# Neighbourhood attention: key and query buffers that live through both images, a first load during the convolution, masks by DMA, three products

## The chip, the cores and the metric

The kernel runs on one core of a Trainium2 chip. The time is device microseconds (us) of one execution; before the change the median of three runs is 3182.85 us, from 3176.22 to 3191.7. The engines are TensorE (PE in the profile; its weight loads are PEld), VectorE (DVE), ScalarE (ACT), GpSimd (POOL) and SyncE (SP), which only issues transfers. A q behind an engine's name is its queue of instructions that do no arithmetic.

## The reference

Two images of 128 channels and 48 x 48 positions pass a network of three parts; the change touches the first.

1. Two group norms, then a 3x3 convolution to q, k and v (128 channels each: 8 heads of 16). q and k of a head are scaled to a fixed length. Each position attends, head by head, to the 7 x 7 positions around it (the window is pushed inwards at the border): the softmax of the 49 products of its q with their k weighs their v. A second 3x3 convolution follows, and the inputs are added.
2. A layer norm, and full attention over 512-token pieces of the 4608 tokens with 8 heads of 48 and a bias that depends on the distance, added to the tokens.
3. A layer norm, and a mixture of 8 experts of which each token takes the best two.

All of it is in float32. The kernel splits a float32 factor into a rounded part, hi, and the rest, lo, and multiplies the parts one by one.

## The kernel before

A stage is a block of one instruction stream per engine; the streams meet in a barrier at its end, and order within a stage comes from semaphores alone. For each image `conv_stage` (from line 293) and `near_stage` (from line 475) run one after the other.

`conv_stage` works on six bands of 8 image rows, 384 positions each. A prologue makes hi and lo of the normed image (ScalarE lines 348 and 357, VectorE line 398). Per band TensorE makes 27 products for each of v, q and k (line 431), ScalarE adds the bias and squares q and k (370, 373), TensorE sums the squares within a head (440), ScalarE takes the root (378), VectorE the reciprocal and the scaled value (407, 410), ScalarE and VectorE split this into hi and lo (382, 414), and SyncE stores the four results in the DRAM scratch `qk_store` (334). From the second band on TensorE, ScalarE and VectorE run a hardware loop. At the end SyncE waits until all stores have landed (line 337):

```
for c in range(NCH):
    sp.wait_ge(S.stored[c], 16 * 8 * (img + 1))
```

`near_stage` makes the attention of four heads (a quad) at a time, two quads per image, six bands of keys each. A score product (line 541) contracts 104 rows: four blocks of 16 dimensions, in which hi and lo of k meet hi and lo of q, and 40 rows of masks, which add a large negative number outside the window. The buffers `k_aug` and `q_aug` hold these 104 rows for all positions. SyncE loads the key blocks, GpSimd the query blocks (`stage`, line 502), each quad in three chunks of two bands, four transfers of 192 KB per chunk and side. Quad 1 overwrites a chunk of quad 0 when TensorE has passed it. The mask rows are fetched per image to `probs` (515, 516) and copied into the buffers by ScalarE and VectorE, once per head (613, 651). The first band's scores wait for chunk 0 and the masks, the second band's for chunk 1, the fourth's for chunk 2. ScalarE takes the exponentials from two score buffers in PSUM (636, 639, 640), so that the scores of a head wait for the exponentials of the head before the last. TensorE weighs v with them (553), ScalarE and VectorE split the sum (621, 658), TensorE gathers it (579), and VectorE divides (661, 663).

## Time and profile before

| | |
|---|---|
| median of three runs | 3182.85 us (3176.22 to 3191.7) |
| the profiled execution | 3195.6 us, span 3193.8 us |
| TensorE busy, granted clock | 2758.7 us (86%), 0.933 |
| VectorE, ScalarE, GpSimd busy | 2019.5, 1464.2, 278.2 us |
| moved by DMA | 71.75 MB, 22 GB/s over the span |

The profile is of one execution, and its times are from the start of the span. Busy leaves out waiting. The granted clock is TensorE's as a share of 2.4 GHz; 0.50 is 1.2 GHz. In a timeline a row is an instruction, or several alike in a row (x12), with the idle time of the engine just before it and what ended that.

### The profile page before, as it was taken

The page shows a single profiled execution, that of the slowest core. Times are in us where ns is not written, and L with a number is a line of the kernel's source. Part 1 is how long each engine was busy: PE and PEld are TensorE (multiplying, and loading weights), DVE is VectorE, ACT ScalarE, POOL GpSimd, SP SyncE. Part 2 cuts the span into 40 slices and gives each one's busy share as a digit, 9 for nine tenths or more (in the row PEclk, how much of TensorE's full clock was granted, in tenths as well). Part 3 has the DMA queues.
Part 4 walks back from the last instruction along what each step waited for, and adds up shares of the span by engine and source line. Part 5 has one row for each costly group of instructions (what it writes and reads, how often), then busy time and mean ns, then how long its engine had stood idle before and what let it go on. Part 6 is the DMA issues. An engine that isn't in the chain of part 4 may idle for free. (4 is left out here: it accounts for less than half of the span.)

```text
span 3193.8 us, 52156 instructions
## 1 busy us (share of the span) xinstructions
PE 2758.7 (86%) x16268; PEld 1866.3 (58%) x16268; DVE 2019.5 (63%) x3853; ACT 1464.2 (46%) x2357; POOL 278.2 (9%) x332
## 2 busy tenths in 40 slices
PE   6657936867999999999999999999999987999999
PEld 5646925743555555555555555455455466888888
DVE  4423424146766676676776777676677647777777
ACT  2244234142444444444444454444444445555555
POOL 0000010030000000000000000000000002111111
PEclk9867966976999999999999999999999977999999
DMA  2280163060000000000000000000000000000000
GB/s 78 58 108 3 50 98 42 11 208 19 3 11 13 12 5 11 12 5 11 13 3 11 13 3 11 14 11 5 11 11 1 1 1 3 3 5 5 5 5 6
DMA packets 112856, 71.75 MB, mean 22 GB/s; under 512 B 80129, under 2 KB 106561, under 8 KB 111849
## 3 DMA queue, kind: packets, MB, share of 16 engines
q1 hardware_dynamic: 110056, 59.14, 8.3%
q0 software_dynamic: 2304, 9.44, 2.3%
q8 instruction: 122, 2.00, 0.4%
q14 instruction: 86, 0.70, 0.2%
q10 hardware_dynamic: 288, 0.48, 0.0%
HBM read 47.67 MB, written 21.36 MB: 22 GB/s over the span
## 5 line engine op out<-in xcount | busy, mean ns | idle before, releaser
L1445 ACT ACTIVATE a_p<-a_s,a_bias_s 128x768 f32<-128x768 f32 (+1 forms) x912 | 743.3, 864 | 719.9 <-PE a_s L1329 478.4
L1514 DVE TENSOR_REDUCE a_tm<-a_m 128x6 f32<-128x768 f32 x864 | 826.5, 957 | 234.7 <-PE a_m L1313 221.1
L1339 PE MATMUL a_o<-a_p,a_v 128*64 128x384 f32 x3456 | 668.3, 503 | 0.3 <-ACT a_p L1445 0.3
L1313 PE MATMUL a_m<-a_k_hl,a_q_hh 64*128 64x384 f32 x1728 | 349.7, 401 | 126.4 <-DVE a_tm L1514 108.9
L1324 PE MATMUL a_s<-a_q_hh,a_k_hl 128*128 128x384 f32 x1728 | 414.7, 357 | 8.5 <-issue 7.3
L1313 PEld LDWEIGHTS a_m<-a_k_hl,a_q_hh 64*128 64x128 f32 x1728 | 164.8, 187 | 405.6 <-DVE a_tm L1514 393.2
L1339 PEld LDWEIGHTS a_o<-a_p,a_v 128*64 128x64 f32 x3456 | 206.3, 136 | 253.7 <-issue 242.3
L1324 PEld LDWEIGHTS a_s<-a_q_hh,a_k_hl 128*128 128x128 f32 x1728 | 290.9, 190 | 73.3 <-issue 59.2
L1329 PE MATMUL a_s<-a_q_lm,a_k_hl 64*128 64x384 f32 x1728 | 281.9, 395 | 0.0
L1294 POOL TENSOR_TENSOR tok<-tok,a_ho 128x384 f32<-128x384 f32 x96 | 96.3, 1003 | 1789.4 <-DVE a_ho L1551 1789.4
L1824 DVE SCALAR_TENSOR_TENSOR e_wf<-e_g_ps,e_b,e_wf 128x384 f32<-128x384 f32 x288 | 177.9, 618 | 112.1 <-ACT e_wf L1784 85.9
L1784 ACT ACTIVATE e_wf<-e_h_ps 128x384 f32<-128x384 f32 x288 | 141.6, 492 | 224.3 <-PE e_h_ps L1746 224.3
L1510 DVE TENSOR_TENSOR a_m<-a_m,a_bias_m 128x128 f32<-128x128 f32 (+2 forms) x640 | 130.0, 244 | 140.7 <-PE a_m L1313 136.0
L1830 DVE TENSOR_TENSOR e_alo<-e_wf,e_ahi 128x384 fp32r<-128x384 f32 x288 | 213.3, 741 | 0.0
L1329 PEld LDWEIGHTS a_s<-a_q_lm,a_k_hl 64*128 64x128 f32 x1728 | 133.4, 186 | 121.1 <-issue 121.1
L1483 DVE SCALAR_TENSOR_TENSOR a_s<-a_bias_s,a_s 128x155 f32<-128x155 f32 (+2 forms) x448 | 136.8, 359 | 61.2 <-PE a_s L1329 60.7
L541 PE MATMUL n_sc<-n_q,n_k 104*128 104x280 f32 (+3 forms) x352 | 74.4, 367 | 99.9 <-DMA n_k<-qk_store 91.7
L1791 ACT ACTIVATE e_ahi<-e_wf 128x384 fp32r<-128x384 f32 x288 | 148.8, 517 | 0.4 <-DVE e_wf L1824 0.4
L1869 POOL TENSOR_TENSOR t<-t,e_wf 128x384 f32 (+1 forms) x96 | 97.6, 1017 | 449.5 <-DVE e_wf L1838 449.5
L541 PEld LDWEIGHTS n_sc<-n_q,n_k 104*128 104x128 f32 x352 | 65.4, 259 | 112.0 <-DMA n_k<-qk_store 93.4
L1759 PE MATMUL e_z_ps<-e_ahi,e_whi 128*128 128x384 f32 x288 | 107.3, 372 | 25.3 <-DVE e_alo L1830 25.3
L1428 ACT ACTIVATE a_k_hl<-a_x,cst 128x384 fp32r<-128x384 f32 x96 | 55.8, 581 | 145.7 <-PE a_x L1306 145.7
(232 smaller groups left out, 4102.5 us busy)
## 6 DMA issues: line engine op xcount, KB each, us to landing
n_q<-qk_store POOLq DMA_DIRECT2D x48, 192.0 KB, 14.8
n_k<-qk_store SPq DMA_DIRECT2D x48, 192.0 KB, 15.6
v_store<-v_sb SPq DMA_DIRECT2D x6, 1152.0 KB, 5.2
a_v<-v_store SPq DMA_DIRECT2D x16, 432.0 KB, 4.1
e_wf<-w SPq DMA_DIRECT2D x3, 1536.0 KB, 9.8
a_q_lm<-max_store SPq DMA_DIRECT2D x192, 1.5 KB
t<-x SPq DMA_DIRECT2D x2, 1152.0 KB, 8.0
qk_store<-c_k_hi SPq DMA_DIRECT2D x12, 192.0 KB, 1.9
```

What stands on the lines that cost most here:

```text
L541: mm = pe.matmul(sc[:, s % 2, bank, at:at + n * (end - col)], k_aug[:, s, tile * TILE:(tile + 1) * TILE], q[:, row:row + n, col:end], star ...
L1313: mm = pe.matmul(m_ps[:, k, 0:BAND], q_hh[b][rows(k), tile(qt)], every_other(k_hl[b], k, group), start=True, stop=True)
L1324: pe.matmul(s_ps[:, 2 * (g % 2) + k, 0:BAND], k_hl[a][:, tile(2 * j + k)], q_hh[a][:, chunk(c)], start=True, stop=False)
L1329: mm = pe.matmul(s_ps[:, 2 * (g % 2) + k, 0:BAND], k_hl[a][rows(k), tile(2 * j + k)], q_lm[a][rows(k), chunk(c)], start=False, stop=True)
L1339: mm = pe.matmul(o_ps[k * HALF:(k + 1) * HALF, 0, 0:BAND], vh[a][:, 2 * j + k, :], probs[:, 2 * ring(a, g) + k, :], start=(j == 0), stop=( ...
L1445: ins = act.activation(probs[:, 2 * ring(a, g) + first:2 * ring(a, g) + last, :], s_ps[:, 2 * (g % 2) + first:2 * (g % 2) + last, 0:BAND], ...
L1483: dve.scalar_tensor_tensor(sc, bias_s[a][:, u0:u0 + near[1] - near[0]], bias_s[a][:, side:side + 1], sc, ALU.subtract, ALU.add).then_inc(s ...
L1514: dve.tensor_reduce(to, m_ps[:, :, 0:BAND].rearrange("p b (t x) -> p b t x", x=TILE), AX.X, ALU.max).then_inc(s["max_read"], 1)
L1784: act.activation(silu[:, i % 2, :], h_ps[:, i % 2, 0:BAND], ACT.Silu).then_inc(s["silu"], 1)
L1791: act.activation(a_hi[:, i % A_RING, :], a_f[:, i % A_RING, :], ACT.Copy).then_inc(s["hi"], 1)
L1824: dve.scalar_tensor_tensor(a_f[:, i % A_RING, :], g_ps[:, i % 2, 0:BAND], b3_sb[:, i:i + 1], silu[:, i % 2, :], ALU.add, ALU.mult).then_in ...
L1830: dve.tensor_tensor(a_lo[:, i % A_RING, :], a_f[:, i % A_RING, :], a_hi[:, i % A_RING, :].bitcast(F32), ALU.subtract).then_inc(s["lo"], 1)
```

## The change

- `k_aug` and `q_aug` are made once, outside the loop over the images. To fit, the convolution's results q and k, hi and lo, and its normed input shrink from the whole image to two bands, with waits before a half is used again; the weights in float32 lie in the buffer of the attention's output, and the root in that of the square. ScalarE's and VectorE's loops over bands are written out.
- The transfers of quad 0 are issued in `conv_stage`. After every second band SyncE waits until the stores of both bands have landed, and loads that chunk of k. GpSimd does the same for q. The wait for all stores at the end goes.
- The masks go to a DRAM scratch, `mask_store`, and from there to all heads' mask rows, by GpSimd's DMA in the first convolution and once for both images.
- Three blocks of 16 rows for four: the product of lo with lo is left out, and a score contracts 88 rows. A chunk takes three transfers per side.

```diff
-AUG = 4 * D0 + ROWCLS + COLCLS
+PARTS = ((0, 1, 0), (0, 0, 1))
+MASK_ROW = 3 * D0
+AUG = MASK_ROW + ROWCLS + COLCLS
...
+                k_aug = sb("n_k", [AUG, QUAD, TOK], F32R, qkv_ctx)
+                q_aug = sb("n_q", [AUG, QUAD, TOK], F32R, qkv_ctx)
...
-        self.stored = [sem(f"c_stored{c}") for c in range(NCH)]
+        self.stored = [sem(f"c_stored{b}") for b in range(BANDS)]
+
+
+def load_heads(eng, S, qk_store, aug, which, quad, ch):
+
+    tokens = slice(ch * CHUNK, (ch + 1) * CHUNK)
+    for r, part in enumerate(PARTS[which]):
+        heads = qk_store[which, part, quad * QUAD * D0:(quad + 1) * QUAD * D0, tokens]
+        eng.dma_start(aug[which][r * D0:(r + 1) * D0, :, tokens].bitcast(F32),
+                      heads.rearrange("(s d) n -> d s n", d=D0)).then_inc(S.staged[which][ch], 16)
...
-        qk = {n: sb(f"c_{n}{img}", [P, TOK], F32R, ctx) for n in ("q_hi", "q_lo", "k_hi", "k_lo")}
-        w_f = sb(f"cw_f{img}", [P, TAPS, 3 * P], F32, ctx) if img == 0 else None
-        h_f = sb(f"ch_f{img}", [P, TOK], F32, ctx)
+        qk = {n: sb(f"c_{n}{img}", [P, 2, BAND], F32R, ctx) for n in ("q_hi", "q_lo", "k_hi", "k_lo")}
+        w_f = o[:, :, :].rearrange("p i n -> p (i n)")[:, 0:TAPS * 3 * P].rearrange("p (t c) -> p t c", t=TAPS)
+        h_f = sb(f"ch_f{img}", [P, 2, BAND], F32, ctx)
...
+        for b in "qk":
+            tmp["root" + b] = tmp["square" + b]
...
-                        sp.dma_start(qk_store[i, j, :, band_cols(n)], qk[f"{b}_{part}"][:, band_cols(n)].bitcast(F32))\
-                          .then_inc(S.stored[n * BAND // CHUNK], 16)
-            for c in range(NCH):
-                sp.wait_ge(S.stored[c], 16 * 8 * (img + 1))
+                        sp.dma_start(qk_store[i, j, :, band_cols(n)], qk[f"{b}_{part}"][:, n % 2, :].bitcast(F32))\
+                          .then_inc(S.stored[n], 16)
+                if n % 2:
+                    for of in (n - 1, n):
+                        sp.wait_ge(S.stored[of], 16 * 4 * (img + 1))
+                    load_heads(sp, NS, qk_store, aug, 0, 0, n // 2)
...
+            if img == 0:
+                for which, mask in enumerate(masks):
+                    pool.dma_start(mask_store[which], mask).then_inc(NS.mask_in, 16)
+                pool.wait_ge(NS.mask_in, 32)
+                for which in range(2):
+                    for s in range(QUAD):
+                        pool.dma_start(aug[which][MASK_ROW:AUG, s, :].bitcast(F32), mask_store[which]).then_inc(NS.masked, 16)
+            for ch in range(NCH):
+                for of in (2 * ch, 2 * ch + 1):
+                    pool.wait_ge(S.stored[of], 16 * 4 * (img + 1))
+                load_heads(pool, NS, qk_store, aug, 1, 0, ch)
...
+                if b >= 2:
+                    act.wait_ge(S.h_lo, done + img + b - 1)
...
-                    act.wait_ge(S.ssq[b], done + n)
+                    act.wait_ge(S.recip[b], done + n)
                     act.activation(order(tmp["square" + b][:, :]), src, ACT.Square,
...
+                    if n >= 2:
+                        act.wait_ge(S.stored[n - 2], 16 * 4 * (img + 1))
...
-            one_band(0)
-            with act.Fori(1, BANDS) as n:
+            for n in range(BANDS):
                 one_band(n)
...
-            sp.dma_start(mask_f[mask_rows, 0:TOK], kmask).then_inc(S.mask_in[0], 16)
-            sp.dma_start(mask_f[mask_rows, TOK:2 * TOK], qmask).then_inc(S.mask_in[1], 16)
-            stage(sp, 0)
+            load_next(sp, 0)
...
-                if gq == q0 and kb == 0:
-                    pe.wait_ge(S.masked[0], QUAD * img + s + 1)
-                    pe.wait_ge(S.masked[1], QUAD * img + s + 1)
+                if unit == 0:
+                    pe.wait_ge(S.masked, 16 * 2 * QUAD)
...
-            act.wait_ge(S.mask_in[0], 16 * (img + 1))
-            for s in range(QUAD):
-                act.activation(k_aug[mask_rows, s, :], mask_f[mask_rows, 0:TOK], ACT.Copy).then_inc(S.masked[0], 1)
```

`load_next` is the part of `stage` that is left in the attention: for quad 1 it waits as before until TensorE has passed a chunk, then calls `load_heads`.

## Rows read from the trace of the kernel before

**Rows 1.** the page: TensorE and the DMA engines in 40 slices

```profile
PE   6657936867999999999999999999999987999999
...
DMA  2280163060000000000000000000000000000000
```

**Rows 2.** by stage: us; busy PE, PEld, DVE, ACT, POOL; clock, DMA share, GB/s

```profile
32.40:148.80 116.40, 102.23 (x528) 95.69 (x528) 49.03 (x46) 30.73 (x59) 0.00 (x0) 0.96 0.11 41
148.80:188.20 39.40, 3.44 (x12) 2.79 (x12) 5.17 (x4) 13.14 (x13) 6.26 (x12) 0.50 0.97 132
188.20:291.00 102.80, 74.06 (x980) 60.62 (x980) 43.91 (x36) 45.90 (x68) 6.06 (x12) 0.72 0.36 49
...
415.00:456.00 41.00, 3.53 (x13) 2.87 (x13) 5.17 (x4) 13.14 (x13) 6.04 (x12) 0.50 0.96 127
```

**Rows 3.** timeline, image 0: start, duration, engine, line, tiles, [idle before]

```profile
146.22 0.46 SPq L334 DMA_DIRECT2D qk_store<-c_q_lo  x1
148.82 0.37 SPq L515 DMA_DIRECT2D n_p<-kmask  x1
...
149.38 6.26 POOL L510 DMA_DIRECT2D n_q<-qk_store  x12 [121.22 <-POOLq L298]
...
173.42 1.62 PE L541 MATMUL n_sc<-n_q,n_k 104*128 104x220 f32 x6 [35.81 <-DMA n_k<-qk_store]
...
188.21 2.15 PE L541 MATMUL n_sc<-n_q,n_k 104*128 104x280 f32 x8 [9.46 <-DMA n_k<-qk_store]
```

**Rows 4.** timeline, image 1, the same points

```profile
412.87 0.46 SPq L334 DMA_DIRECT2D qk_store<-c_q_lo  x1
...
442.75 1.62 PE L541 MATMUL n_sc<-n_q,n_k 104*128 104x220 f32 x6 [38.58 <-DMA n_k<-qk_store]
...
455.91 2.16 PE L541 MATMUL n_sc<-n_q,n_k 104*128 104x280 f32 x8 [7.83 <-DMA n_k<-qk_store]
```

**Rows 5.** TensorE's waits in attention, image 0: total us, times, longest

```profile
PE n_nd L579 <- DVE n_olo L658: 21.8, 12, 3.8
```

**Rows 6.** SyncE's waits at the end of the convolution, image 0

```profile
SPq L337 <- DMA qk_store<-c_q_lo: 1.7, 1, 1.7
```

**Rows 7.** timeline of ScalarE, first band's third head

```profile
178.46 0.44 ACT L640 ACTIVATE n_p<-n_sc,hscale 128x220 f32<-128x220 f32 x1
```

**Rows 8.** DMA engines' busy tenths, 40 slices of 0.375 us from 200

```profile
DMA  0000005999899879999699998999969995930000
```

**Rows 9.** timeline of TensorE in attention, both images

```profile
194.44 2.16 PE L541 MATMUL n_sc<-n_q,n_k 104*128 104x280 f32 x8 [0.18 <-ACT n_p L636]
...
203.70 1.35 PE L541 MATMUL n_sc<-n_q,n_k 104*128 104x280 f32 x8
...
232.28 1.41 PE L541 MATMUL n_sc<-n_q,n_k 104*128 104x242 f32 x5 [2.69 <-issue]
...
269.31 1.44 PE L541 MATMUL n_sc<-n_q,n_k 104*128 104x220 f32 x6
...
461.93 1.63 PE L541 MATMUL n_sc<-n_q,n_k 104*128 104x280 f32 x8 [0.59 <-ACT n_p L636]
...
468.72 1.14 PE L541 MATMUL n_sc<-n_q,n_k 104*128 104x280 f32 x8
```

**Rows 10.** the page's groups: the score products

```profile
L541 PE MATMUL n_sc<-n_q,n_k 104*128 104x280 f32 (+3 forms) x352 | 74.4, 367 | 99.9 <-DMA n_k<-qk_store 91.7
```

**Rows 11.** timeline, image 0: two bands' stores, a square, a hi

```profile
127.76 0.32 SPq L334 DMA_DIRECT2D qk_store<-c_k_hi  x1
...
130.82 0.57 ACT L373 ACTIVATE c_square_q<-c_acc_q,par 128x384 f32<-128x384 f32 x1
...
140.48 0.52 ACT L382 ACTIVATE c_q_hi<-c_normed_q 128x384 f32 x1 [2.25 <-DVE c_normed_q L410]
...
144.88 0.32 SPq L334 DMA_DIRECT2D qk_store<-c_k_hi  x1
```

**Rows 12.** the keys' tile: us from issue to landing

```profile
DMA to landing us min/median/max: 3.5/15.6/38.1
```

More of the change, by code:

```diff
@@ L413, in one_band @@
                     dve.wait_ge(S.hi[b], done + n + 1)
-                    dve.tensor_tensor(qk[b + "_lo"][:, bass.ds(n * BAND, BAND)], tmp["normed" + b][:, :],
-                                      qk[b + "_hi"][:, bass.ds(n * BAND, BAND)].bitcast(F32),
+                    if n >= 2:
+                        dve.wait_ge(S.stored[n - 2], 16 * 4 * (img + 1))
+                    dve.tensor_tensor(qk[b + "_lo"][:, n % 2, :], tmp["normed" + b][:, :],
+                                      qk[b + "_hi"][:, n % 2, :].bitcast(F32),
                                       ALU.subtract).then_inc(S.lo[b], 1)
-            one_band(0)
-            with dve.Fori(1, BANDS) as n:
+            for n in range(BANDS):
                 one_band(n)
@@ L492, in near_stage, with load_next @@
         block = ctx.enter_context(nc.Block())
-        mask_rows = slice(4 * D0, AUG)
-        mask_f = probs[:, :, :].rearrange("p a b -> p (a b)")
-        aug = (k_aug, q_aug)
-        def stage(eng, which):
-            parts = (0, 1, 0, 1) if which == 0 else (0, 0, 1, 1)
-            for quad in range(QUADS):
-                for ch in range(NCH):
-                    if quad:
-                        last = min(2 * ch + 2, BANDS - 1)
-                        eng.wait_ge(S.scores, ((q0 + quad - 1) * BANDS + last) * QUAD + QUAD)
-                    tokens = slice(ch * CHUNK, (ch + 1) * CHUNK)
-                    for r, part in enumerate(parts):
-                        heads = qk_store[which, part, quad * QUAD * D0:(quad + 1) * QUAD * D0, tokens]
-                        eng.dma_start(aug[which][r * D0:(r + 1) * D0, :, tokens].bitcast(F32),
-                                      heads.rearrange("(s d) n -> d s n", d=D0)).then_inc(S.staged[which][ch], 16)
+        def load_next(eng, which):
+            for quad in range(1, QUADS):
+                for ch in range(NCH):
+                    last = min(2 * ch + 2, BANDS - 1)
+                    eng.wait_ge(S.scores, ((q0 + quad - 1) * BANDS + last) * QUAD + QUAD)
+                    load_heads(eng, S, qk_store, (k_aug, q_aug), which, quad, ch)
         @block.sync
         def _(sp):
-            sp.dma_start(mask_f[mask_rows, 0:TOK], kmask).then_inc(S.mask_in[0], 16)
-            sp.dma_start(mask_f[mask_rows, TOK:2 * TOK], qmask).then_inc(S.mask_in[1], 16)
-            stage(sp, 0)
+            load_next(sp, 0)
         @block.gpsimd
         def _(pool):
-            stage(pool, 1)
+            load_next(pool, 1)
         def band_at(g):
@@ L588, in _ @@
                     for which in range(2):
[L589 removed]
+                        pe.wait_ge(S.staged[which][ch], 16 * len(PARTS[which]) * (gq + 1))
                 for s in range(QUAD):
@@ L648, in _ @@
         def _(dve):
-            dve.wait_ge(S.mask_in[1], 16 * (img + 1))
-            for s in range(QUAD):
-                dve.tensor_copy(q_aug[mask_rows, s, :], mask_f[mask_rows, TOK:2 * TOK]).then_inc(S.masked[1], 1)
             for quad in range(QUADS):
```

30 lines of the change are left out of this document (13 added, 17 removed).

## The prediction

> **What bounds the kernel now.** I read the views from the outside in. First the page's slices of 80 us [rows 1]: TensorE is at 9 tenths from the eleventh slice on, but ragged before it, and where the DMA digit is 8 and 6 (third and sixth slice) TensorE's is 5 and 3. Then the table by stage [rows 2]: in the 39.4 us from 148.8 and the 41.0 us from 415, where the neighbourhood attention of either image starts, TensorE works 3.4 and 3.5 us while the DMA engines are busy 97 and 96% of the time. In these two stretches transfers bound. In the convolution ahead TensorE is busy 102.2 of 116.4 us and DMA 11%, so transfers have room there. In the rest of the attention TensorE is busy 74 of 102.8 us and DMA 36%.
>
> The timeline shows how the stretch is made up [rows 3]. The convolution's last store is issued at 146.22, the attention's first transfer at 148.82, and the first score runs at 173.42, after 35.81 us of waiting for a transfer; the second band's scores start at 188.21, after another 9.46 us. In image 1 the same points are 412.87 for the store, 442.75 and 455.91, with waits of 38.58 and 7.83 us [rows 4]. The next largest wait of TensorE in this stage, 21.8 us in twelve pieces, is for the split of the output on VectorE [rows 5]: that one the change doesn't touch.
>
> **The change part by part, in the profiled execution (3195.6 us; span 3193.8).**
>
> *First wait.* The loads of chunks 0 and 1 (bands 0 to 3) now go out during the convolution, after its second and fourth band. Chunk 2 needs the last band, so SyncE and GpSimd issue it last: three transfers of k, three of q, behind the wait for the stores. The stores have landed when SyncE's 1.7 us wait ends [rows 6]: 146.22 + 0.46 + 1.7 = 148.4. SyncE then needs 3 x 0.46 = 1.4 us, at the price of a store's issue, and GpSimd 3 x 0.52 = 1.55, from 6.26 us for twelve [rows 3]. The barrier behind costs what it costs now, 148.82 - 148.4 = 0.4. So attention starts at 148.4 + 1.55 + 0.4 = 150.4 instead of 173.42: 23.0 us less. Image 1: 412.87 + 0.46 + 1.7 = 415.0, start at 417.0 instead of 442.75: 25.7 us less.
>
> *Second wait.* Chunk 1 has then been there for tens of us. What is late next for the second band's first scores is the score buffer, free when ScalarE has taken the exponentials of the third head, at 178.46 + 0.44 = 178.9 [rows 7]; with 0.1 of hand-over 179.0 instead of 188.21: 9.2 us less. In image 1, at the same 5.6 us behind the first score, 448.3 instead of 455.91: 7.6 us less.
>
> *Third chunk.* Its six transfers are in flight as the stage starts. Eight of the same size were served in 11.1 us (30 slices of 0.375 us with activity) [rows 8]; six then take 8.3 and are in by about 159 and 426. Their first reader is the fourth band. From the first score to the second band are 5.6 us, from there to the fourth band 203.70 - 188.21 = 15.5, in image 1 468.72 - 455.91 = 12.8 [rows 3, 4, 9]. It is read at 171 and 435, with 12 and 9 us to spare: no new wait.
>
> *Masks.* The two loads from the mask inputs, four ScalarE copies and four VectorE copies per image go. All of it lies under the transfer wait, so I count nothing for it. In their place GpSimd moves 2 x 360 KB from DRAM to DRAM and 8 x 360 KB on chip, once, in the first convolution: 3.7 MB, at 1.57 MB in 11.1 us some 26 us [rows 8]. GpSimd does nothing else between its memsets and the third band, and TensorE reads no mask before the attention. Zero; if all of it stood in the way, 26 us.
>
> *Three products of 16 rows.* A quad's load falls from 24 transfers to 18. Quad 1's loads are waited for in neither image, so nothing. The scores contract 88 rows for 104: at the most 16/104 of 74.4 us on TensorE in both images [rows 10], 11 us, at the least nothing. I take nothing, since what sets the pace there is the chain through VectorE [rows 5].
>
> *Small rings in the convolution.* ScalarE's square of q now waits for the reciprocal of the band before. That precedes the band's stores in VectorE's order, and they are issued from 127.76, before the square at 130.82 [rows 11]: at least 3 us of slack. The two-slot rings for hi and lo wait for a store issued two bands earlier (rival 3). The wait of the prologue falls on ScalarE, ahead of bands that TensorE reads later. The loops of ScalarE and VectorE are written out: nothing on the path, since TensorE sets the pace and keeps its loop.
>
> *TensorE's clock.* It is granted 0.50 (1.2 GHz) when the attention starts, after idle time, and 0.72 on average over the rest [rows 2]. It will still start after some 13 us without a product. Ten bands from the second on take 269.31 - 188.21 = 81.1 us, 8.1 each; a band at 2.4 GHz takes 468.72 - 461.93 = 6.8, one at 1.2 GHz 203.70 - 194.44 = 9.3 [rows 3, 9]. If the pattern moved wholly to either level, that is 13 us less or 12 more per image. I take zero, as the start is cold in both kernels, and keep most of these ends for the range.
>
> *Code.* One wait of 2.69 us, at 232.28 in the second quad's first band, has no releaser [rows 9]. I count neither its loss nor a new one. The Trainium skill, "Runtime: NRT & Kernel Launch", section "Instruction fetch mechanics", says that a sequencer fetches its next 16 KiB of instructions over a DMA queue while it runs the current ones. By that rule the start of the stage, which now meets six transfers and fresh code at once, could stall once per image at the price of that row, and the sum would be 5.4 us higher.
>
> *Sum.* 23.0 + 9.2 + 25.7 + 7.6 = 65.5 us: 3195.6 - 65.5 = 3130.1. The profiled execution is 12.7 us (0.4%) above the median of 3182.85; a gain made of waits is carried over in us: **3117**.
>
> **Rivals.**
> 1. *The third chunk isn't hidden.* The barrier behind the convolution could hold until the six transfers have landed, or the fourth band could wait for them. Each image then loses up to 8.3 + 2 us: 3117 + 21 = **3138**. For it: SyncE and GpSimd leave the block with transfers in flight, which they don't now. Against: the wait for the stores is written out, at line 337, which a barrier that waited for transfers would make needless.
> 2. *The convolution pays for the loads.* The bursts and the masks cost TensorE about what they saved: 65 us, 5.4 us in each of twelve bands. For it: they fall into a stage in which TensorE is 88% busy. Against: that stage moves its stores now and TensorE still has only 14 us without work in it. It ends near **3178**, no measurable change.
> 3. *The rings make the stores the bound.* The hi of band n+2 must find band n's store landed. It comes 2 x 17.1 - 4.4 = 29.8 us after that store's issue (stores of successive bands at 127.76 and 144.88, hi at 140.48) [rows 11]. Stores now land in about 2 us. But transfers of the same 192 KB took up to 38.1 us [rows 12] when 39.4 us x 132 GB/s = 5.2 MB stood in the queues [rows 2], and masks, loads and stores now share them. Each us over 29.8 costs 4 bands x 2 images x 1 us. At 38.1 the whole gain is gone, from 40 us on the kernel is measurably slower, at 42 us it loses 98 - 65 = 33 us: **3215**. Against: a pair of bands takes 34 us and its six loads 8.3, so the queues empty between bursts. The Trainium skill, "DMA: Bandwidth & Descriptors", section "Issuing engines are not separate DMA queues", has the transfers of all issuing engines interleave on the same 16 engines; by that rule this rival would come about.
>
> **How the numbers follow.** Forecast 0.72; rival 1 0.14; rival 2 0.06; rival 3 0.04; and 0.04 for a gain some 25 us larger (clock wholly at 2.4 GHz, the code wait gone, 88 rows cheaper). Faster: 0.72 + 0.14 + 0.04 = 0.90; same 0.06; slower 0.04. Half a per cent, 16 us, is about what a measurement of this kernel can tell from no change. The range is 3117 less 23 (most of the clock's lower end in both images) and, on the other side, rival 1 with 7 us more for a part of the clock's upper end: 3094 to 3145. Rivals 2 and 3 and the larger gain lie outside it.
>
> **What would show it.** First scores about 2 us after the last store has landed, in both images, and the second band's 5.6 us later. TensorE waits for no transfer in either attention stage. The convolution of image 0 takes 116 us from its first product to the attention plus the 1.6 of the last issues, with the DMA digits raised after every second band. The attention from the second band on takes 101 to 103 us. The prediction is wrong if a score waits for a transfer or for code, if the convolution grows by more than 3 us beyond that, or if the granted clock in the attention moves far from 0.72.

## The result

The changed kernel takes 3157.04 us, the median of four runs (3155.55 to 3159.98), against 3182.34 for the kernel before, measured beside it (3176.22 to 3191.7). The ratio is 0.9910, with a 95% interval of 0.9893 to 0.9928. It is faster, by 25 us where 65 were forecast, and lies outside the range of 3094 to 3145.

| | before | after |
|---|---|---|
| the profiled execution, span | 3195.6, 3193.8 us | 3159.98, 3157.8 us |
| TensorE busy, granted clock | 2758.7 us, 0.933 | 2772.6 us, 0.935 |
| VectorE, ScalarE, GpSimd busy | 2019.5, 1464.2, 278.2 us | 2009.4, 1449.3, 277.4 us |
| moved by DMA | 71.75 MB | 69.15 MB |

The page of the changed kernel, in 40 slices of 79 us: TensorE, the granted clock, and the DMA engines. They answer to [rows 1].

```profile
PE   6777877859999999999999999899999978999999
...
PEclk9867967869999999999999999999999968999999
DMA  3430340240000000000000000000000000000000
```

The slices of TensorE that were 5 and 3, the third and the sixth, are both 7 now, and the DMA's bursts are 4 at the most. The order of work has moved as the change says. What didn't come is seen where the neighbourhood attention starts. The timeline of image 0 in the changed kernel, from the convolution's last store to the scores of the first and the second band (compare [rows 3]):

```profile
145.60 0.45 SPq L350 DMA_DIRECT2D qk_store<-c_q_lo  x1
147.77 1.26 SPq L301 DMA_DIRECT2D n_k<-qk_store  x3
148.26 1.52 POOL L301 DMA_DIRECT2D n_q<-qk_store  x3 [32.69 <-DMA qk_store<-c_q_lo]
...
160.04 1.59 PE L556 MATMUL n_sc<-n_q,n_k 88*128 88x220 f32 x6 [22.81 <-ACTq L625]
...
164.29 2.12 PE L556 MATMUL n_sc<-n_q,n_k 88*128 88x280 f32 x8 [0.30 <-ACT n_p L649]
```

The same points of image 1 (compare [rows 4]):

```profile
390.82 0.45 SPq L350 DMA_DIRECT2D qk_store<-c_q_lo  x1
...
393.50 1.52 POOL L301 DMA_DIRECT2D n_q<-qk_store  x3 [32.34 <-DMA qk_store<-c_q_lo]
...
405.39 1.59 PE L556 MATMUL n_sc<-n_q,n_k 88*128 88x220 f32 x6 [22.86 <-PEq L312]
...
409.68 2.12 PE L556 MATMUL n_sc<-n_q,n_k 88*128 88x280 f32 x8 [0.30 <-ACT n_p L649]
```

The last store is issued at 145.60, its issue ends at 146.05, SyncE and GpSimd send the third chunk behind it, and GpSimd's issue ends at 149.78. The first score runs at 160.04. In the 10.26 us between, no transfer is issued, and the timeline is empty until 159.81, when ScalarE loads a table. The releaser named there is ScalarE's queue at line 625, its first entry in the new block, in image 1 TensorE's at line 312, the convolution's block: a block boundary, no data. From the first score to the second band are 4.25 and 4.29 us, with no wait for a transfer.

By stages, in the changed kernel: us; busy PE, PEld, DVE, ACT, POOL; granted clock, DMA share, GB/s. The lines are the convolution of image 0, the gap behind it up to the first score and up to the second band, and the attention of image 0 and image 1 from the second band on (compare [rows 2]):

```profile
32.40:147.80 115.40, 101.84 (x528) 95.33 (x528) 48.94 (x46) 30.59 (x59) 7.04 (x14) 0.96 0.36 87
147.80:160.00 12.20, 0.00 (x0) 0.00 (x0) 0.00 (x0) 0.18 (x1) 1.52 (x3) 0.50 0.69 97
147.80:164.29 16.49, 3.44 (x12) 2.81 (x13) 0.00 (x0) 4.26 (x8) 1.52 (x3) 0.50 0.51 72
164.29:270.03 105.74, 79.14 (x980) 64.91 (x980) 43.91 (x36) 46.73 (x71) 4.57 (x10) 0.68 0.25 35
409.68:515.47 105.79, 79.26 (x980) 64.60 (x980) 43.91 (x36) 46.72 (x70) 4.55 (x9) 0.68 0.26 35
```

The stretch of 39.4 us up to the second band is now 16.5, and 12.2 of it are without a product of TensorE. The convolution carries the loads (DMA share 0.36 for 0.11) at the same cost. But each attention stage takes 105.7 to 105.8 us, at a granted clock of 0.68, where [rows 2] have 102.8 at 0.72 for image 0 (image 1 of before took 101.4).

### The profile page after: what moved, and what is told of

Its sections match the earlier page's. It is cut to its first block and busy times, and to the rows that moved or that the text cites. A ratio compares the mean times of both kernels' runs of the same rounds, so it can differ in the third digit from the quotient of the medians.

```text
span 3157.8 us, 51909 instructions
## 1 busy us (share of the span) xinstructions
PE 2772.6 (88%) x16268; PEld 1876.4 (59%) x16268; DVE 2009.4 (64%) x3845; ACT 1449.3 (46%) x2349; POOL 277.4 (9%) x330
## 2 busy tenths in 40 slices
DMA packets 111682, 69.15 MB, mean 22 GB/s; under 512 B 79928, under 2 KB 106360, under 8 KB 110496
## 5 line engine op out<-in xcount | busy, mean ns | idle before, releaser
L1875 POOL TENSOR_TENSOR t<-t,e_wf 128x384 f32 (+1 forms) x96 | 97.7, 1018 | 450.0 <-DVE e_wf L1844 450.0
L556 PE MATMUL n_sc<-n_q,n_k 88*128 88x280 f32 (+3 forms) x352 | 77.2, 378 | 48.6 <-PEq L312 22.9
L1543 DVE TENSOR_TENSOR a_k_hl<-a_x,a_k_hl 64x256 fp32r<-64x256 f32 x192 | 68.2, 355 | 62.5 <-ACT a_k_hl L1434 60.2
```

## What the experiments were to tell apart

Two questions came from this, and a third from the rest of the kernel, which takes 2642.3 us from the second image's last neighbourhood row to the end, 5.8 more than before.

1. What holds the block boundary for 10 us: GpSimd's transfers alone until they have landed (theory 1), or any transfer in flight, or the data?
2. Why is the clock lower: the number of contracted rows, 88 for 104 (theory 2), or the new order of work, with a shorter pause ahead of it?
3. Are there waits for code, and do they move with the positions of instructions?

In the results, "start" is the time from the end of the last store's issue to the first score, and "stage" the time from the second band's first score to the next stage's first row, each as image 0 / image 1. Ratios are to the kernel before, measured beside each kernel; medians of different rows are better compared by them.

| kernel | median us | ratio, interval | start us | stage us | clock |
|---|---|---|---|---|---|
| before, first profile | 3182.34 | 1 | 26.7 / 29.4 | 103.0 / 101.4 | .72 / .72 |
| before, once more | 3184.15 | 0.9997 [0.9982, 1.0011] | 26.1 / 27.1 | 96.9 / 99.5 | .78 / .74 |
| after | 3157.04 | 0.9910 [0.9893, 0.9928] | 14.0 / 14.1 | 105.7 / 105.8 | .68 / .68 |
| q's last chunk in the next block | 3132.08 | 0.9826 [0.9809, 0.9844] | 3.7 / 3.6 | 105.8 / 102.7 | .68 / .70 |
| k's last chunk in the next block | 3146.95 | 0.9873 [0.9855, 0.9890] | 10.5 / 10.3 | 106.8 / 99.8 | .66 / .72 |
| q's last chunk by SyncE | 3131.63 | 0.9822 [0.9801, 0.9844] | 5.1 / 5.0 | 101.3 / 104.6 | .70 / .68 |
| after with four products | 3154.55 | 0.9906 [0.9888, 0.9924] | 17.8 / 16.6 | 98.2 / 99.9 | .78 / .76 |
| four products, q in the next block | 3126.57 | 0.9808 [0.9791, 0.9825] | 4.2 / 4.0 | 97.7 / 98.7 | .80 / .74 |
| q in the next block, zeros to 104 rows | 3118.32 | 0.9776 [0.9759, 0.9794] | 3.7 / 3.6 | 99.7 / 96.0 | .72 / .77 |
| q in the next block, zeros to 128 rows | 3111.03 | 0.9758 [0.9742, 0.9774] | 3.7 / 3.6 | 92.9 / 92.9 | .81 / .81 |
| q in the next block, waits put back | 3130.85 | 0.9813 [0.9794, 0.9832] | 3.7 / 3.7 | 105.9 / 105.8 | .68 / .68 |
| zeros to 128 rows and waits put back | 3107.02 | 0.9743 [0.9720, 0.9767] | 3.7 / 3.7 | 92.5 / 92.2 | .81 / .83 |
| before with three products | 3176.63 | 0.9974 [0.9957, 0.9991] | 23.8 / 24.0 | 100.1 / 106.8 | .72 / .66 |
| before, zeros to 128 rows | 3174.86 | 0.9964 [0.9949, 0.9979] | 25.6 / 25.0 | 93.7 / 91.0 | .83 / .82 |

## What holds the block boundary

**q's last chunk in the next block.** GpSimd issues the three transfers of chunk 2 first thing in the attention's block, instead of last in the convolution's.

```diff
-            for ch in range(NCH):
+            for ch in range(NCH - 1):
                 for of in (2 * ch, 2 * ch + 1):
                     pool.wait_ge(S.stored[of], 16 * 4 * (img + 1))
                 load_heads(pool, NS, qk_store, aug, 1, 0, ch)
...
         @block.gpsimd
         def _(pool):
+            load_heads(pool, S, qk_store, (k_aug, q_aug), 1, 0, NCH - 1)
             load_next(pool, 1)
```

> Chunk 2 of q is issued by GpSimd as the first thing in the attention's block and no longer at the end of the convolution's; k stays. Theory 1 (the barrier at the end of the convolution holds until GpSimd's transfers have landed): first score some 8 to 10 us sooner in both images, 12 us behind the last store's issue becomes about 4, time 3157 - 18 = 3139 us. Theory 2 (it holds until all transfers, SyncE's too, have landed): 3 to 4 us sooner per image, since k alone lands sooner than k and q together, 3150 us. Theory 3 (the wait is for code or for something else): first score stays where it is, 3157 us.

Measured: 3132.08 us, 25 us less than the changed kernel. The timeline of this kernel, image 0:

```profile
147.17 1.26 SPq L301 DMA_DIRECT2D n_k<-qk_store  x3
...
149.13 1.59 PE L557 MATMUL n_sc<-n_q,n_k 88*128 88x220 f32 x6 [12.51 <-ACTq L626]
149.31 1.52 POOL L301 DMA_DIRECT2D n_q<-qk_store  x3 [34.44 <-POOLq L312]
...
153.38 2.12 PE L557 MATMUL n_sc<-n_q,n_k 88*128 88x280 f32 x8 [0.29 <-ACT n_p L650]
```

SyncE's three transfers of k are issued in the old block at 147.17, and the first score runs at 149.13, before they can have landed (their tile shows 3.6 to 6.1 us from issue to landing). So SyncE's transfers don't hold the boundary. The start is 3.7 and 3.6 us behind the last store; the prediction had 3.72 and 3.67, though by another sum (see below). q's chunk, sent 1.7 us later behind the last store than in the changed kernel, makes nobody wait.

**k's last chunk in the next block**, the counterpart: q's stays in the convolution, k's goes.

```diff
-                    load_heads(sp, NS, qk_store, aug, 0, 0, n // 2)
+                    if n < BANDS - 1:
+                        load_heads(sp, NS, qk_store, aug, 0, 0, n // 2)
...
         @block.sync
         def _(sp):
+            load_heads(sp, S, qk_store, (k_aug, q_aug), 0, 0, NCH - 1)
             load_next(sp, 0)
```

> Chunk 2 of k is issued by SyncE as the first thing in the attention's block; q stays at the end of the convolution's. Theory 1 (GpSimd's transfers alone hold the barrier): first score 2 to 4 us sooner than in the changed kernel, as q then has the engines to itself, 3150 us. Theory 2 (all transfers hold it): the same 2 to 4 us, so this run alone does not tell the two apart, but with the run that moves q it does: that one gains 8 to 10 us per image by theory 1 only. Theory 3: no change, 3157 us.

Measured: 3146.95 us. The timeline, image 0:

```profile
148.42 1.52 POOL L301 DMA_DIRECT2D n_q<-qk_store  x3 [32.77 <-DMA qk_store<-c_q_lo]
156.31 1.25 SPq L301 DMA_DIRECT2D n_k<-qk_store  x3
...
156.65 1.59 PE L558 MATMUL n_sc<-n_q,n_k 88*128 88x220 f32 x6 [19.27 <-ACTq L627]
```

GpSimd's issue ends at 149.94, and the boundary falls at about 156.3, when SyncE sends its first row of the new block. q's three transfers have the DMA engines for themselves here and land 4.0 to 5.8 us after issue; in the changed kernel they share them with k's:

```profile
L301 POOL DMA_DIRECT2D n_q<-qk_store x3: 512/512/512, 148.3 to 149.3; - x3
...
DMA to landing us min/median/max: 6.8/8.6/9.4
```

(the tile of q around the boundary of the changed kernel: rows of that tile by engine, and us from issue to landing). Last issue plus longest landing is 149.4 + 5.8 = 155.2 here and 149.3 + 9.4 = 158.7 there; the first scores run at 156.65 and 160.04, 1.4 us behind in both. The boundary moves with the landing of GpSimd's transfers.

**q's last chunk by SyncE.** All six transfers stay in the convolution's block, but SyncE issues them.

```diff
                     load_heads(sp, NS, qk_store, aug, 0, 0, n // 2)
+                    if n == BANDS - 1:
+                        load_heads(sp, NS, qk_store, aug, 1, 0, n // 2, NS.q_last)
```

(GpSimd leaves that chunk out, and TensorE waits for it on a semaphore of its own.)

> The changed kernel with the three transfers of q's last chunk of the first quad issued by SyncE behind k's three, inside the convolution's block, instead of by GpSimd. No transfer leaves the block: six are still in flight when it ends. Theory 1 (the end of the block waits for GpSimd's transfers to have landed, not for SyncE's): the first score starts 3.6 to 5 us behind the last store landed, as with q's chunk issued in the next block, and the median lies at 3130 to 3136. Rival (any transfer of that chunk holds the block, or q's data does, whoever issues it): the start stays at 10 to 14 us and the median at 3147 to 3157.

Measured: 3131.63 us, as with q in the next block. Its timeline, image 0, and then the tile of q around it:

```profile
147.32 1.26 SPq L301 DMA_DIRECT2D n_k<-qk_store  x3
148.62 1.36 SPq L301 DMA_DIRECT2D n_q<-qk_store  x3
...
150.68 1.59 PE L559 MATMUL n_sc<-n_q,n_k 88*128 88x220 f32 x6 [13.90 <-ACTq L631]
```

```profile
L301 SPq DMA_DIRECT2D n_q<-qk_store x3: 426/426/427, 148.6 to 149.6; - x3
...
DMA to landing us min/median/max: 7.4/8.5/9.3
```

The last of the six is issued by 149.98 and the first score runs at 150.68, though q's transfers take 7.4 to 9.3 us to land. Six transfers in flight hold nothing when SyncE sent them. What held the block was neither the chunk nor its bytes, but that GpSimd had sent three of them. The trace's row of a GpSimd transfer doesn't show this: it is 1.52 us long for three. The Trainium skill, "Perfetto Trace Analysis", section "DMA Instruction — SWDGE (GPSIMD)", says that the profiler's end of such a transfer is the end of writing its descriptors, not of moving the data. The runs agree: 1.52 us of row against 6.8 to 9.4 us to landing.

The end of the block shows it too. There each engine's queue runs an instruction named DRAIN; these are SyncE's and GpSimd's at line 312 in the changed kernel (count: shortest / median / longest ns, start in us):

```profile
L312 SPq DRAIN  x1: 122/122/122, 149.1 to 149.1; - x1
L312 POOLq DRAIN  x1: 10372/10372/10372, 149.1 to 149.1; - x1
```

SyncE's takes 0.12 us with three transfers in flight. GpSimd's takes 10.37 us and ends at 159.5, 0.8 us after the last of its transfers has landed, at 158.7. It takes 6.78 us with q's three alone and 13.70 with four products, where it ends 0.8 and 1.0 us after GpSimd's last landing. With q's chunk in the next block or sent by SyncE it is over at 124.6 and 124.8 in image 0, behind the second chunk and long before the end of the convolution. The kernel before has the same two rows where GpSimd and SyncE reach the end of image 0's attention, with quad 1's transfers in flight from both until 242.9 and 242.8 us (last issue plus longest landing):

```profile
L482 POOLq DRAIN  x1: 19499/19499/19499, 224.4 to 224.4; - x1
L482 SPq DRAIN  x1: 122/122/122, 224.6 to 224.6; - x1
```

GpSimd's lasts 19.5 us, to 243.9, and SyncE's 0.12. There it cost nothing, since the attention goes on until 291 us.

## Why the clock is lower

**The kernel before, once more.** Nothing is edited; it gives a second profile.

> The kernel before, as a run of its own, for a second profile of it. Theory A (the part of the kernel behind the neighbourhood attention takes as long in both kernels, and its 2636.8 us in the first profile of before against 2642.6 us of after is scatter between executions): its rest here lies anywhere from 2615 to 2645 us, and the ratio is 1.000 within 0.4%. Theory B (the change made the rest slower, by the 10 to 15 us that the profiled gain of 41.8 us exceeds the timed one of 25.3): the rest is near 2625 us here, as the median of before would have it, and layer 0 ends at 557 as in the first profile.

Measured: 3184.15 us, and a profiled execution of 3179.46, 16.1 us shorter than the first. Its attention stages by the same view as above:

```profile
185.71:282.57 96.86, 68.36 (x980) 55.63 (x980) 43.92 (x36) 45.83 (x69) 6.11 (x13) 0.78 0.38 52
443.35:542.85 99.50, 72.35 (x980) 59.23 (x980) 43.93 (x36) 45.89 (x68) 6.10 (x12) 0.74 0.37 51
```

and image 1 of the first profile of before:

```profile
455.91:557.31 101.40, 73.28 (x980) 60.39 (x980) 43.92 (x36) 45.91 (x68) 6.07 (x12) 0.72 0.37 51
```

VectorE's and ScalarE's busy times agree to 0.1 us; TensorE's is 68.4 and 72.4 us against 74.1 and 73.3. So one kernel's stage time varies by 6 us with the granted clock, and a single profile isn't enough to size a change of it. The rest of the kernel takes 2634.8 us here for 2636.5, so it is not where the two profiles differ: theory B is out.

**The changed kernel with four products**, the last part of the change undone alone: 104 rows.

```diff
-PARTS = ((0, 1, 0), (0, 0, 1))
-MASK_ROW = 3 * D0
+PARTS = ((0, 1, 0, 1), (0, 0, 1, 1))
+MASK_ROW = 4 * D0
```

> The changed kernel with four blocks of 16 rows as before (104 rows, lo with lo too), all else as changed. Theory 4 (88 rows for 104 let the granted clock in the attention fall, 0.68 for 0.72, which costs 2.8 and 4.4 us): the clock in the attention goes back to 0.72, the attention from the second band on takes 102 us again in place of 105.5, against 2 x 3 us more for the third chunk's eight transfers at the barrier: 3156 us. Rival (the clock's pattern follows when the stage starts, not the rows): the clock stays at 0.68 and the run is 6 us slower, 3163 us.

Measured: 3154.55 us. Its stages:

```profile
167.10:265.28 98.18, 68.39 (x980) 56.09 (x980) 43.93 (x36) 46.63 (x70) 6.11 (x13) 0.78 0.35 49
407.62:507.47 99.85, 70.74 (x980) 58.60 (x980) 43.92 (x36) 46.69 (x70) 6.09 (x12) 0.76 0.35 49
```

They are 7.6 and 5.9 us shorter than in the changed kernel. The start is 3.8 and 2.5 us later, since GpSimd has four transfers for three to land, and so the medians differ by only 2.5 us, which their intervals don't tell apart. Two effects of this part of the change had largely cancelled in the total. **With q's last chunk in the next block too**, the first of them goes:

> Four products (lo with lo too, 104 rows) and q's last chunk in the attention's block. Both effects found so far are taken from separate runs and should add: first score some 4 us behind the end of the last store's issue, clock 0.76 to 0.78, second band to end 98 to 100 us, 3132 - 11 = 3121 us. Rival (the longer load of the third chunk, eight transfers with q's four issued later, is now waited for by the fourth band): a wait for a transfer of a few us in each image, 3127 us.

Measured: 3126.57 us, 5.5 less than the same kernel with three products, though the two intervals overlap. The median is the rival's 3127, but not for its reason: no score waits for a transfer in either stage, and two waits of 4.39 and 1.88 us have no releaser (see the waits for code). The stages are 97.7 and 98.7 us. By these stages fewer rows bought nothing on TensorE and cost clock.

**Rows of zeros.** If the rows matter and not the products, zeros must do it. Three products, q's chunk in the next block, and 16 or 40 rows of zeros behind the masks, written once by GpSimd in the first convolution (7.8 us per buffer with 128 rows) ahead of the masks.

```diff
-AUG = MASK_ROW + ROWCLS + COLCLS
+AUG = 128
+MASK_END = MASK_ROW + ROWCLS + COLCLS
...
+                pool.wait_ge(S.zeroed, 3)
+                for i, buf in enumerate(aug):
+                    pool.memset(buf[64:AUG, :, :].bitcast(F32), 0.0).then_inc(NS.padded, 1)
+                    pool.wait_ge(NS.padded, i + 1)
```

> With q's last chunk in the attention's block, three products, but the score products contract 104 rows: 16 rows of zeros, written once by GpSimd, are added in both buffers. Transfers stay as they are. Theory 4a (what lifts the granted clock from 0.68 to 0.77 in the run with four products is the number of rows that TensorE contracts): clock 0.72 to 0.78 in the attention, second band to end 98 to 102 us per image, 3132 - 10 = 3122 us. Theory 4b (it is the contents of the rows, or the longer transfers, not their number): clock 0.68 to 0.70, 103 to 106 us, 3132 us.

> The same with zeros up to 128 rows. Theory 4a: the clock rises further, 0.8 or more, second band to end 95 to 99 us, 3132 - 16 = 3116 us. Theory 4b: 0.68 to 0.70 and 3132 us.

Measured: 3118.32 us with 104 rows and 3111.03 with 128, against 3132.08 with 88; the intervals of 104 and 128 rows overlap, that of 88 lies clear of both. The stages, first at 104 rows, then at 128:

```profile
153.95:253.62 99.67, 73.21 (x980) 59.92 (x980) 43.92 (x36) 46.63 (x70) 4.57 (x10) 0.72 0.29 41
382.79:478.79 96.00, 68.45 (x980) 56.48 (x980) 43.93 (x36) 46.61 (x70) 4.56 (x9) 0.77 0.31 42
```

```profile
154.00:246.90 92.90, 64.57 (x980) 53.60 (x980) 43.93 (x36) 46.60 (x70) 4.59 (x10) 0.81 0.32 44
376.24:469.13 92.89, 65.17 (x980) 53.59 (x980) 43.93 (x36) 46.56 (x70) 4.57 (x9) 0.81 0.33 44
```

The number of products, their columns and the work of VectorE and ScalarE are the same in all three; TensorE's busy time falls from 79.2 and 76.3 us to 73.2 and 68.5, and to 64.6 and 65.2, as the granted clock rises.

**The same on the kernel before**, once with three products alone, where the masks go to the front rows, and once with its four products and 24 rows of zeros.

```diff
-AUG = 4 * D0 + ROWCLS + COLCLS
+MASKS = ROWCLS + COLCLS
+AUG = MASKS + 3 * D0
...
-        mask_rows = slice(4 * D0, AUG)
+        mask_rows = slice(0, MASKS)
...
-            parts = (0, 1, 0, 1) if which == 0 else (0, 0, 1, 1)
+            parts = (0, 1, 0) if which == 0 else (0, 0, 1)
```

> The kernel before with three products alone: 88 rows instead of 104 (the mask rows moved to rows 0 to 39), 36 transfers of k and q each instead of 48, everything else as before. Theory 2 (fewer rows, lower granted clock): from the second band to the end each neighbourhood stage takes 103 to 107 us at a clock of 0.66 to 0.70, against 97 to 103 at 0.72 to 0.78, while the wait ahead of the first score gets 2 to 6 us shorter because three quarters of the bytes are moved: median 3172 to 3190, no gain from the fewer bytes. Rival (the lower clock of the changed kernel comes from the buffers, the order or the missing pause, not from the rows): stages at 97 to 103 us, clock 0.72 to 0.78, and the median 3170 to 3178.

Measured: 3176.63 us, which lies in both expected ranges. The stages:

```profile
178.97:279.11 100.14, 72.97 (x980) 60.52 (x980) 43.91 (x36) 45.98 (x68) 4.57 (x10) 0.72 0.26 37
435.23:542.01 106.78, 80.65 (x980) 66.35 (x980) 43.92 (x36) 45.95 (x68) 4.55 (x9) 0.66 0.25 36
```

Image 0 is in the rival's range (100.1 us, 0.72) and image 1 in theory 2's (106.8, 0.66). By itself this run decides nothing. The start is 2 to 5 us earlier and the second band comes 10.0 and 10.1 us behind the first score, for 14.8 and 13.2 in [rows 3, 4], so fewer bytes did help where transfers bound.

```diff
+MASKS = ROWCLS + COLCLS
+AUG = 128
...
+            dve.memset(k_aug[96:AUG, :, :].bitcast(F32), 0.0).then_inc(S.padded[0], 1)
...
+            pool.memset(q_aug[96:AUG, :, :].bitcast(F32), 0.0).then_inc(S.padded[1], 1)
```

> The kernel before with its four products kept and 24 rows of zeros added in both buffers, 128 rows instead of 104 (mask rows moved to rows 0 to 39, products to 40 to 103, zeros written to rows 96 to 127 ahead of the transfers by VectorE for k and by GpSimd for q). The zeros put 4 to 10 us ahead of the transfers of each image. Theory 2 (the granted clock follows the number of rows, in any kernel): from the second band to the end each neighbourhood stage takes 92 to 95 us at a clock of 0.79 to 0.83, so 5 to 10 us less per image than before, and the median lies at 3165 to 3195. Rival (zero rows raise the clock only with the buffers and the order of the changed kernel): both stages at 97 to 103 us, clock 0.72 to 0.78, and the median at 3190 to 3205.

Measured: 3174.86 us, faster than before although each image's loads start behind the zeros. The stages:

```profile
187.41:281.06 93.65, 62.45 (x980) 51.09 (x980) 43.92 (x36) 45.80 (x68) 6.08 (x13) 0.83 0.45 60
442.78:533.73 90.95, 64.18 (x980) 52.66 (x980) 43.92 (x36) 45.84 (x68) 6.07 (x12) 0.82 0.44 63
```

93.7 and 91.0 us at 0.83 and 0.82: the rows do it in the old order too, with the long pause ahead of the stage. So neither the order nor the pause is the reason.

Over all profiles, the stage takes 104.3 us on average at 88 rows (99.8 to 106.8, twelve stages), 99.1 at 104 (96.0 to 103.0, ten) and 92.5 at 128 (91.0 to 93.7, six). How the products come to be slower is seen in the tile of the scores (count: shortest / median / longest ns), for the changed kernel, for the second profile of before, and for before with 128 rows:

```profile
L556 PE MATMUL n_sc<-n_q,n_k x352: 239/376/602, 160.0 to 498.3; 88*128 88x280 f32 x64, 88*128 88x154 f32 x64, 88*128 88x220 f32 x32, 88*128 88x242 f32 x16
```

```profile
L541 PE MATMUL n_sc<-n_q,n_k x352: 239/329/603, 171.9 to 525.6; 104*128 104x280 f32 x64, 104*128 104x154 f32 x64, 104*128 104x220 f32 x32, 104*128 104x242 f32 x16
```

```profile
L546 PE MATMUL n_sc<-n_q,n_k x352: 242/298/602, 170.9 to 517.0; 128*128 128x280 f32 x64, 128*128 128x154 f32 x64, 128*128 128x220 f32 x32, 128*128 128x242 f32 x16
```

Shortest and longest are the same for 88, 104 and 128 rows, 239 to 242 and 602 to 603 ns: at either level of the clock a product costs what its columns cost. What changes is how many run at the upper level of 2.4 GHz. In these three the median falls from 376 to 329 and 298 ns, but two other kernels with 128 rows have 329 too; the mean of all 352, over all profiles, is 375 to 380 ns at 88 rows, 349 to 367 at 104 and 335 to 343 at 128. The Trainium skill, "TensorE: Matmul & The Clock Gate", section "LDWEIGHTS (loading the stationary operand)", says that a weight load's time depends on its columns and not on the rows it fills. The trace agrees: the weight loads of the scores take 186 ns at the shortest and 338 at the longest with 88, 104 and 128 rows, and the equal ends above say the same of the products. That rule would make 88 rows free, and what it leaves to the clock is the 5 us per image.

## Waits for code

**The two waits put back.** TensorE's stream in the changed kernel is shorter, as the waits for the masks fall from two per head of the first band, in both images, to one in all. Here they are back, with q's chunk in the next block.

```diff
-                if unit == 0:
+                if gq == q0 and kb == 0:
                     pe.wait_ge(S.masked, 16 * 2 * QUAD)
+                    pe.wait_ge(S.mask_in, 32)
```

> Three products, q's last chunk in the attention's block, and TensorE's two waits ahead of each first-band score back in place, on counts that have long been reached: only the number of TensorE's instructions ahead of the full attention changes, back to that of before. Theory 5 (the full attention takes 1890.5 us in four runs of changed kernels against 1886.7 and 1883.3 of before because code is fetched at another place: one of its three unexplained waits of TensorE is 5.0 to 5.7 us, where it was 2.4): that wait is 2.4 us again, the full attention takes 1884 to 1888 us, 3132 - 3 = 3129 us. Rival (it is scatter between executions, or where scratch tensors lie in DRAM): the wait stays at 5 us, 1890 us, 3132 us.

Measured: 3130.85 us against 3132.08, which their intervals don't tell apart. The trace does. TensorE's timeline in the full attention, 1321 to 1325 us after its first load, in the second profile of before, in the changed kernel, and in this one:

```profile
2009.89 0.96 PE L1324 MATMUL a_s<-a_q_hh,a_k_hl 128*128 128x384 f32 x4 [2.50 <-issue]
```

```profile
1986.86 1.44 PE L1330 MATMUL a_s<-a_q_hh,a_k_hl 128*128 128x384 f32 x4 [5.00 <-issue]
```

```profile
1962.66 0.96 PE L1332 MATMUL a_s<-a_q_hh,a_k_hl 128*128 128x384 f32 x4 [2.10 <-issue]
```

No releaser is seen for this wait; it is 2.50 us in before, 5.00 in the changed kernel and 4.8 to 5.7 in seven of its variants, and 2.10 with the waits back. Only instructions far ahead of it differ. So it hangs on where the instructions stand, and some 2.5 us of the 5.8 that the rest of the kernel got longer are this.

What it waits for shows among the DMA packets of the kind instruction. In the second profile of before one of 16,384 bytes runs from 2006.76 to 2008.12, and the wait ends at 2009.89; with the waits back one runs from 1959.93 to 1960.89, and the wait ends at 1962.66. In the changed kernel the wait goes on past the packet of 1981.27 to 1982.41 and ends at 1986.86, behind a second one, of 1984.56 to 1985.51. It is so in all 14 profiles: the six short waits end 1.8 to 1.9 us after one packet, the eight long ones 1.3 to 1.4 us after a further one. So the rows show them as waits for code.

**Zeros to 128 rows and the waits put back**, both together:

> The kernel with q's last chunk in the next block and zero rows up to 128, with TensorE's two waits per head of the first band put back, that is the instruction positions nearer to those of before. If the longer fetch wait near 1325 us of the full attention is a matter of position it falls from 4.8 to 2.1 to 2.5 us and the full attention from 1890.7 to about 1887: median 3107 to 3111. If not, 3111 and the wait at 5. The clock in the two neighbourhood stages stays at about 0.81.

Measured: 3107.02 us, the lowest median of all; the wait is 2.52 us. Its interval overlaps that of the kernel without the waits (3111.03), so that step isn't measured apart. Against both kernels shown here it is faster: 0.9743 [0.9720, 0.9767] of before, where the change has 0.9910.

In the neighbourhood attention the wait of 2.69 us in [rows 9] is gone. All five profiles of kernels with four products have one at that place, the first band of quad 1 of image 0, of 1.1 to 4.7 us; in nine with three products none is over 0.24. With four products and q in the next block:

```profile
193.11 0.99 PE L557 MATMUL n_sc<-n_q,n_k 104*128 104x220 f32 x4 [4.39 <-issue]
```

There quad 1's loads are eight transfers per chunk, not six. The wait ends 1.6 to 1.7 us after a packet of instructions in all five. That packet starts 1.7 to 4.2 us after quad 1's first score, and in the nine with three products between 1.3 us before it and 0.5 us after. The run above and the one with zeros to 104 rows give TensorE the same number of instructions; in the latter the packet starts 0.4 us after the first score instead of 4.0, and there is no wait. That the transfers in flight delay the packet is the reading that fits; these two runs differ in their zeros too.

## Why the prediction was wrong, step by step

The forecast for the profiled execution was 3130.1 us, and it took 3159.98, 29.9 more. By terms:

| term | forecast | measured | miss |
|---|---|---|---|
| start, image 0 | 3.72 | 13.99 | +10.3 |
| start, image 1 | 3.67 | 14.12 | +10.4 |
| first score to second band, both | 11.2 | 8.5 | -2.6 |
| stage from the second band, both | 204.4 (as before) | 211.5 | +7.2 |
| convolutions | as before | | -1.5 |
| the rest of the kernel | as before | | +5.8 |
| outside the span | 1.8 | 2.2 | +0.4 |

The remaining 9.8 us of the miss of 40 are the base (and 0.3 is rounding, as in the terms, which add up to 30.0): the profiled execution of before was 12.7 us above the median, that of after 2.9.

- **What bounds the kernel** was read rightly: the two stretches in which TensorE worked 3.4 us of 40 are 16.5 and 16.7 us now. (TensorE's digits are not all 9 from the eleventh slice on: two near the end are 8 and 7, in a part that the change doesn't touch.)
- **First wait: the step that failed**, in the words "The barrier behind costs what it costs now, 148.82 - 148.4 = 0.4". That price was taken where no transfer of GpSimd was in flight. With three of them it is 10.3 us per image. The issues held: 1.26 us on SyncE for 1.4, 1.52 on GpSimd for 1.55. That the start is 3.7 us behind the last store once GpSimd leaves the block with nothing in flight, as forecast, is in part luck: GpSimd's 1.55 us are no longer in it, and the boundary takes 0.7 us behind SyncE's issues (148.43 to 149.13) for 0.4.
- **Second wait.** The score buffer came free as said; 4.25 us behind the first score for 5.6, 1.3 us better in each image.
- **Third chunk.** Hidden: in the changed kernel it has landed at 158.7, before the first score, and with q's chunk sent at 149.31 in the next block no score waits for a transfer either. (The 30 slices that its price was read from are 11.25 us, not 11.1, which changes nothing.)
- **Masks.** Zero held. GpSimd issues them between 27.64 and 36.3 us, and the last has landed at 48.0, long before the attention.
- **Three products: mis-sized, in sign.** "I take nothing", with a gain of 11 us as the other end. A loss wasn't among the bounds, and it was a loss: 5 us per image at 88 rows against 104, through the clock. The rows show it in [rows 2] against the windows above, VectorE and ScalarE equal, TensorE longer.
- **Small rings.** Nothing on the path held: ScalarE's only wait for the prologue's rings is 0.3 us, stores land in 1.8 to 2.1 us at the end of the convolution, and the convolution of image 0 takes 115.4 us.
- **TensorE's clock.** "I take zero, as the start is cold in both kernels". The start is at 1.2 GHz in both, but the level of the stage behind it isn't given by the start. The change to 88 rows lowered it to 0.68. The term measured +7.2 against the first profile of before and +15.2 against the second.
- **Code.** Counted at nothing, and nearly so in total: 2.7 us gone in the first stage, 2.5 more in the full attention. The rule of the Trainium skill, "Runtime: NRT & Kernel Launch", section "Instruction fetch mechanics", by which the prediction put a stall at the stage's start, didn't show there: the changed kernel has no such row in either stage. That code comes in pieces of 16 KiB over a DMA queue is seen in the packets above (16,384 bytes each).
- **Sum.** Carrying the gain over to the median in us assumed that the base's 12.7 us would stay above. Half of the difference between the two profiles of before lies in the very stages that the change touches (8.0 of 16.1 us, at a clock of 0.78 and 0.74), and 4.5 more in the starts up to the second band, so it was no constant.

Of the rivals, the first came about in part: the barrier did hold until transfers had landed, at 20.7 us in both images for 21. Its reason against, that the written wait for the stores would then be needless, spoke of SyncE's transfers and was right of them. GpSimd issues nothing in the convolution of before (no work in [rows 2], idle for 121 us in [rows 3]), so this boundary couldn't speak of GpSimd's. The end of the attention could: the rival's reason for it, that the two engines don't leave a block with transfers in flight in before, overlooks that both reach that end with quad 1's transfers in flight, and GpSimd's DRAIN of 19.5 us beside SyncE's of 0.12 had the answer. The question was one for each issuing engine. The second and third didn't: the convolutions lost nothing.

SyncE's waits around the boundary in the changed kernel (total us, times, longest) are the block's end, 10.5 us, and the stores, 1.7 as in [rows 6]; none of these rows names a transfer of GpSimd; only the DRAIN does:

```profile
SPq L312 <- PEq L312: 10.5, 1, 10.5
SPq L354 <- DMA qk_store<-c_q_lo: 1.7, 1, 1.7
```

Open stay some 3 us by which the rest of the kernel differs without a row that says why (it scatters from 2632.8 to 2642.3 us over these profiles), and why the four real products with q in the next block are 8 us slower in the median than 104 rows with zeros, of which 6.3 us are the two waits for code in its stages (4.39 and 1.88).

## What to carry to other kernels

A transfer moved ahead of a block's end isn't free because its data is not needed there: ask which engine issues it, and let an engine whose transfers hold the boundary send them from the next block, or have SyncE send them. Fewer contracted rows are no gain where products cost by their columns, and can be a loss; where a stage runs below 2.4 GHz, read its granted clock in more than one profile, ahead of and behind every edit that changes what TensorE is fed. Before a transfer moves ahead of a block's end, look for the DRAIN of its engine at a block's end in the trace you have. When a total moves by less than expected, lay the stages side by side first: here two losses, 21 us at the blocks' ends and some 10 through the clock, stood beside the gain. Up to the second band that gain is there in full, 68 us for 65.5 over both images against the first profile of before, once q's last chunk goes out in the next block.

## What the runs showed of the hardware that was not expected

- The end of a block waits for GpSimd's transfers to have landed: 14.0 us of start with three in flight beside k's, 10.5 alone, 17.8 with four, 3.7 without. GpSimd's DRAIN ends 0.3 to 1.0 us after its last transfer has landed. With six of SyncE's in flight the start is 5.1, 1.4 more for issuing three more, and SyncE's DRAIN takes 0.12 us.
- The granted clock of a stage rose with the rows that its products contract, zeros included: 0.66 to 0.72 at 88, 0.72 to 0.80 at 104, 0.81 to 0.83 at 128, in the old order of work and in the new. 40 rows of zeros are worth 21 us of 3132.
- A wait of TensorE without a releaser, some 1.5 ms behind the edit, doubled from 2.5 to 5.0 us and went back with a few instructions put in; it ends 1.3 to 1.9 us after a packet of instructions, and the long one after a second packet.
